# Last feed-forward: a list of the token of every slot and rows gathered by the loop, in place of rows scattered into zeroed sparse slots

### What is the reference?

```python
def _L1_ffn_ref(hidden_states, gate_w, gate_up_w, down_w):
    # H = 256, F = 1024, E = 8, TOP_K = 2
    x = hidden_states.reshape(-1, h)
    probs = softmax(x @ gate_w.T, axis=-1)
    topw, sel = jax.lax.top_k(probs, TOP_K)
    topw = topw / jnp.sum(topw, axis=-1, keepdims=True)
    combine = jnp.sum(one_hot(sel, E) * topw[..., None], axis=1)
    gu = jnp.einsum('th,efh->etf', x, gate_up_w)
    gate, up = (gu[..., :F], gu[..., F:])
    hact = up * gelu(gate)
    expert_out = jnp.einsum('etf,ehf->eth', hact, down_w)
    return jnp.einsum('eth,te->th', expert_out, combine)

x = x + _L1_attn_ref(_layernorm(x), ...)
x = x + _L1_ffn_ref(_layernorm(x), gate_w, gate_up_w, down_w)
```

### What was edited?

The tensor x_slots and its zeroing go. SyncE stores the normalized rows, with their weights and row numbers, in order of the tokens into x_rows, a DRAM tensor of 2049 rows whose row 0 is zero. Each token's rank within its expert is split into a tile and a row of that tile; GpSimd makes a one-hot of the row, scaled by the token's number, VectorE makes one of the tile, and 32 products on TensorE, summed in one PSUM tile, give the token of every slot (0 for a slot that has none). The loop's rows are then gathered from x_rows by indirect DMAs of GpSimd, four tiles ahead of its accumulating store: the first two in the routing stage, the others in the loop. The weights of four experts are loaded in the routing stage, those of the other four at the start of the loop. The layer norm's first group is followed by two groups rather than one, and the first rows of the experts' slots are summed in three doubling steps.

```diff
--- before.py
+++ after.py
...
         RC = sb("rc", [P, TPC, NX])
...
         ln = layer_norm_buffers(a)
         ln["mhalf"] = g["mhalf"]
@@ -1715,25 +1715,22 @@
 XE1 = D + 4
 
 
-VT_TILES = NE1 * TILES + 2 * TILES
-
-
 class SlotTables:
 
 
     def __init__(self, nc, a, XP, dram, out):
-        self.xs = nc.dram_tensor("x_slots", (VT_TILES * P, XE1), F32, kind="Internal").ap()
+        self.xr = nc.dram_tensor("x_rows", (1 + TOK, XE1), F32, kind="Internal").ap()
         self.router = a.sb("router_w", [P, KT, NE1])
         self.before = a.sb("before", [P, P])
         self.iota = a.sb("iota", [P, NE1])
-        self.base = a.sb("first_row", [P, NE1])
+        self.rows, self.row_no = a.sb("rows", [P, P]), a.sb("row_no", [P, TILES])
         self.tile_no = a.sb("tile_no", [P, SLOT_TILES])
         self.partition_no = a.sb("partition_no", [P, 1])
-        self.loaded, self.made, self.zeroed = a.sem("tables_loaded"), a.sem("zeros_made"), a.sem("slots_zeroed")
+        self.loaded, self.made, self.zeroed = a.sem("tables_loaded"), a.sem("zeros_made"), a.sem("spare_rows_zeroed")
         self.x_stored = [a.sem(f"x_stored{c}") for c in range(PASSES)]
         self.loads = [(self.router[:, :, :], dram["ffn1_rT"].rearrange("(k p) n -> p k n", p=P)),
                       (self.before[:, :], dram["before"]), (self.iota[:, :], dram["iota32"][:, 0:NE1]),
-                      (self.base[:, :], dram["first_row"]),
+                      (self.rows[:, :], dram["iota128"]), (self.row_no[:, :], dram["row_no"]),
                       (self.tile_no[:, :], dram["tile_no"].rearrange("a t -> (a t)").partition_broadcast(P)),
                       (XP[:, :, D + 3].unsqueeze(2), dram["row_no1"].unsqueeze(2)),
                       (self.partition_no[:, :], dram["partition_no"])]
@@ -1747,8 +1744,7 @@
         for dst, src in self.loads:
             sp.dma_start(dst, src).then_inc(self.loaded, 16)
         sp.wait_ge(self.made, 1)
-        sp.dma_start(self.xs.rearrange("(t p r) d -> p t (r d)", p=P, r=4),
-                     zeros[:, :].unsqueeze(1).to_broadcast([P, VT_TILES // 4, 4 * XE1])).then_inc(self.zeroed, 16)
+        sp.dma_start(self.xr[0:1, :], zeros[0:1, :]).then_inc(self.zeroed, 16)
         sp.dma_start(self.out[0:P, :], zeros[:, 0:D]).then_inc(self.zeroed, 16)
 
...
@@ -1767,15 +1763,22 @@
         W = sb("w_experts", [P, NE1 * WE])
 
 
-        carve = Carve(W[:, (NE1 - 1) * WE:NE1 * WE])
-        POS = sb("slots", [P, TOP, TILES], U32)
+        EARLY = NE1 // 2
+        carve = Carve(W[:, EARLY * WE:NE1 * WE])
+        XF = XP[:, :, :].rearrange("p t d -> p (t d)")
+        XS = XF[:, 3 * F1:3 * F1 + 2 * XE1].rearrange("p (i d) -> p i d", i=2)
+        LI = sb("token_of_slot", [P, SLOT_TILES], U32)
         E32 = sb("tile_expert", [1, SLOT_TILES], U32)
-        T32 = sb("tile_rows", [1, SLOT_TILES], U32)
         EF = sb("tile_expert_f", [P, SLOT_TILES])
         PN = pre.partition_no
-        xs = pre.xs
+        xr = pre.xr
         s_we = [sem(f"expert{e}_loaded") for e in range(NE1)]
-        s_sc = sem("rows_scattered")
+        s_xs = [sem(f"rows_gathered{i}") for i in range(2)]
+
+        def gather(pool, t):
+
+            pool.indirect_dma_start(XS[:, t % 2, :], None, xr, bass.IndirectOffsetOnAxis(ap=LI[:, t:t + 1], axis=0)
+                                    ).then_inc(s_xs[t % 2], 16)
 
         def load_expert(sp, e):
             gu = W[:, e * WE:e * WE + GU].rearrange("p (k n) -> p k n", k=KT)
...
@@ -1834,8 +1842,13 @@
             with nc.Block() as block:
                 @block.sync
                 def _(sp):
-                    for e in range(NE1 - 1):
+                    for e in range(EARLY):
                         load_expert(sp, e)
+                    rows = xr[1:1 + TOK, :].rearrange("(t p) d -> p t d", p=P)
+                    for c in range(PASSES):
+                        sp.wait_ge(s_xn, c * TPC + TPC)
+                        sp.wait_ge(s_wt, c + 1)
+                        sp.dma_start(rows[:, own(c), :], XP[:, own(c), :]).then_inc(s_xd, 16)
 
                 @block.tensor
                 def _(pe):
@@ -1864,6 +1877,16 @@
                         nc.tensor.matmul(pC[c % 2][:, 1], ONE[:, :], CN[:, own(c), :], start=True, stop=True
                                          ).then_inc(s_rk, 1)
 
+                    def token_list():
+
+                        for i in range(TOP):
+                            pe.wait_ge(s_oht, i + 1)
+                            for t in range(TILES):
+                                pe.wait_ge(s_ohp, TOP * t + i + 1)
+                                mm = nc.tensor.matmul(pT[0][0][:, 0:SLOT_TILES], OHP[:, i, t, :], OHT[:, i, t, :],
+                                                      start=(i == 0 and t == 0), stop=(i == TOP - 1 and t == TILES - 1))
+                        mm.then_inc(s_li, 1)
+
                     pe.wait_ge(pre.loaded, pre.all_loaded)
                     turn(0)
                     for c in range(PASSES):
@@ -1871,6 +1894,7 @@
                         if c + 1 < PASSES:
                             turn(c + 1)
                         ranks(c)
+                    token_list()
 
                 @block.vector
                 def _(dve):
...
                             ins = nc.vector.tensor_tensor(SX[:, i, own(c)], SL[:, own(c), :], OH[:, i, own(c)], ALU.mult)
                         step(ins)
                         for i in range(TOP):
-                            ins = nc.vector.tensor_reduce(PF[:, i, own(c)], SX[:, i, own(c)], AX.X, ALU.add)
+                            ins = nc.vector.tensor_reduce(RO[:, i, own(c)], SX[:, i, own(c)], AX.X, ALU.add)
                         step(ins)
-                        nc.vector.tensor_copy(POS[:, :, own(c)], PF[:, :, own(c)]).then_inc(s_pos, 1)
-
-                    moments(0, TPC)
+                        for i in range(TOP):
+                            ins = nc.vector.tensor_tensor(
+                                GH[:, i, own(c), :], RO[:, i, own(c)].unsqueeze(2).to_broadcast([P, TPC, TILES - 1]),
+                                TH[:, 1:TILES].unsqueeze(1).to_broadcast([P, TPC, TILES - 1]), ALU.is_ge)
+                        step(ins)
+                        for i in range(TOP):
+                            ins = nc.vector.tensor_reduce(HI[:, i, own(c)], GH[:, i, own(c), :], AX.X, ALU.add)
+                        step(ins)
+                        nc.vector.scalar_tensor_tensor(out=LO[:, :, own(c)], in0=HI[:, :, own(c)], scalar=-float(P),
+                                                       in1=RO[:, :, own(c)], op0=ALU.mult, op1=ALU.add).then_inc(s_lo, 1)
+
+                    moments(*GROUPS[0])
                     nc.vector.memset(ONE[:, :], 1.0)
-                    nc.vector.memset(TB[:, 0:1], 0.0)
-                    shift(1, 0, TPC)
-                    moments(TPC, TILES)
+                    nc.vector.memset(TB[:, 0, 0:1], 0.0)
+                    shift(1, *GROUPS[0])
+                    moments(*GROUPS[1])
                     for t in range(1, TILES):
-                        ins = nc.vector.memset(TH[:, t:t + 1], float(t * P))
-                    step(ins)
+                        nc.vector.memset(TH[:, t:t + 1], float(t * P))
+                    step(nc.vector.memset(CP[:, 0, :], 0.0))
+                    shift(2, *GROUPS[1])
+                    moments(*GROUPS[2])
                     dve.wait_ge(pre.loaded, pre.all_loaded)
-                    step(nc.vector.tensor_copy(CP[:, 0, :], pre.base[:, :]))
-                    shift(2, TPC, TILES)
+                    shift(3, *GROUPS[2])
                     for c in range(PASSES):
                         route(c)
                         weights(c)
-                        slots(c)
-                    step(nc.vector.tensor_tensor(CT[:, :], CP[:, TILES, :], pre.base[:, :], ALU.subtract))
+                        own_ranks(c)
                     step(nc.vector.tensor_tensor(
-                        NG[:, :, 1:TILES], CT[:, :].unsqueeze(2).to_broadcast([P, NE1, TILES - 1]),
+                        NG[:, :, 1:TILES], CP[:, TILES, :].unsqueeze(2).to_broadcast([P, NE1, TILES - 1]),
                         TH[:, 1:TILES].unsqueeze(1).to_broadcast([P, NE1, TILES - 1]), ALU.is_gt))
                     step(nc.vector.tensor_reduce(NT[:, :], NG[:, :, 1:TILES], AX.X, ALU.add))
-                    step(nc.vector.tensor_scalar(NT[:, :], NT[:, :], 1.0, None, ALU.add))
-                    nc.vector.tensor_scalar(LW[:, :], NT[:, :], -1.0, float(TILES), ALU.mult, ALU.add)
-                    for e in range(NE1):
-                        step(nc.vector.tensor_tensor(TB[:, e + 1:e + 2], TB[:, e:e + 1], NT[:, e:e + 1], ALU.add))
+                    step(nc.vector.tensor_scalar(TB[:, 0, 1:NE1], NT[:, 0:NE1 - 1], 1.0, None, ALU.add))
+                    for n in range(3):
+                        d = 1 << n
+                        nc.vector.tensor_copy(TB[:, n + 1, 0:d], TB[:, n, 0:d])
```

(106 more changed lines are left out.)

### What does the profiler show before the change?

How to read it: one execution, slowest core, us unless ns; L and a number is a source line. 1 busy time by engine, 2 the same in 40 slices (tenths; PEclk the granted TensorE clock), 3 DMA queues, 4 the chain that set the end, 5 groups by cost and what they waited for, 6 DMA issues and landing times. The chain is left out here.

```text
span 1805.2 us, 35953 instructions
## 1 busy us (share of the span) xinstructions
PE 1547.3 (86%) x12206; PEld 1139.4 (63%) x12207; DVE 940.4 (52%) x2564; ACT 753.5 (42%) x1668; POOL 601.3 (33%) x589
## 2 busy tenths in 40 slices
PE   5999761948999999999999997795469999999997
PEld 3655551837888878787878785464335665566554
DVE  2578753537575757676757573576412222222222
ACT  4664430436666666666666663552111111111111
POOL 3467513744333334342424241453601111111111
PEclk9999965969999999999999998896579999999999
DMA  7000056632222122121212121933941111111110
GB/s 228 27 3 2 2 146 226 196 117 73 60 59 59 58 58 63 53 67 50 73 44 73 44 74 32 386 116 124 400 173 24 21 23 21 23 21 23 20 23 12
DMA packets 118824, 148.91 MB, mean 82 GB/s; under 512 B 18754, under 2 KB 106946, under 8 KB 116674
## 3 DMA queue, kind: packets, MB, share of 16 engines
q1 hardware_dynamic: 108498, 129.74, 23.2%
q0 software_dynamic: 10224, 17.78, 4.3%
HBM read 99.88 MB, written 47.61 MB: 82 GB/s over the span
## 5 line engine op out<-in xcount | busy, mean ns | idle before, releaser
L1342 PE MATMUL L1x_pS<-L1x_ctx_t_parts,L1x_queries_to_context 128*128 128x258 f32 x1536 | 212.0, 288 | 13.2 <-DVE L1x_probs L1575 12.2
L1342 PEld LDWEIGHTS L1x_pS<-L1x_ctx_t_parts,L1x_queries_to_context 128*128 128x128 f32 x1536 | 197.2, 191 | 19.4 <-DVE L1x_probs L1575 8.5
L1342 PE MATMUL L1x_pM<-L1x_qt_parts,L1x_ctx_parts 128*128 128x512 f32 x768 | 196.5, 404 | 14.2 <-DVE L1x_qt_parts L1564 12.6
L1683 POOL TENSOR_TENSOR L1x_ctx_t_parts<-L1x_ctx_t,L1x_ctx_t_parts 128x514 fp32r<-128x514 f32 x64 | 76.6, 1197 | 388.4 <-ACT L1x_ctx_t_parts L1641 388.4
L2175 POOL DMA_INDIRECT out<-L1fe_y,L1fe_rows x39 | 60.6, 1555 | 428.0 <-DVE L1fe_y L2223 406.6
L2157 ACT ACTIVATE all_x<-L1fe_pG 128x512 f32<-128x512 f32 x78 | 46.6, 597 | 336.7 <-PE L1fe_pG L2104 336.7
L1342 PEld LDWEIGHTS L1x_pM<-L1x_qt_parts,L1x_ctx_parts 128*128 128x128 f32 x768 | 140.2, 188 | 54.5 <-DVE L1x_qt_parts L1564 17.6
L1654 ACT ACTIVATE L1x_pS<-L1x_pS,L1x_neg_max 128x257 f32<-128x257 f32 x256 | 114.8, 449 | 100.7 <-DVE L1x_neg_max L1557 94.5
L2127 PE MATMUL L1fe_pY<-L1f_w_experts,all_x 128*128 x624 | 144.9, 385 | 9.3 <-ACT all_x L2165 9.2
L2104 PE MATMUL L1fe_pG<-L1f_w_experts,all_x 128*128 x312 | 148.6, 599 | 1.2 <-DVE all_x L2185 1.2
L2104 PE MATMUL L1fe_pU<-L1f_w_experts,all_x 128*128 x312 | 149.4, 601 | 0.1
(11 more groups left out here) (257 smaller groups left out, 2909.8 us busy)
## 6 DMA issues: line engine op xcount, KB each, us to landing
x_slots<-L_zeros SPq DMA_DIRECT2D x1, 20800.0 KB, 56.0
L1x_ctx_t<-in_ctxT SPq DMA_DIRECT2D x64, 257.0 KB, 2.7
L1x_ctx<-in_ctx SPq DMA_DIRECT2D x64, 256.0 KB, 2.7
L1f_w_experts<-in_ffn_gu SPq DMA_DIRECT2D x8, 2048.0 KB, 20.1
L1x_ctx_last_rows<-in_ctx_last SPq DMA_DIRECT2D x64, 128.0 KB
L1f_w_experts<-in_ffn_d SPq DMA_DIRECT2D x8, 1024.0 KB, 17.3
x_slots<-L0fr_zeros SPq DMA_DIRECT2D x1, 6168.0 KB, 27.6
L0fe_xs<-x_slots SPq DMA_DIRECT2D x24, 257.0 KB, 3.1
```

Source lines behind the costliest of these rows:

```text
L1342: mm = nc.tensor.matmul(out, lhs(x), rhs(y), start=(first and n == 0), stop=(last and n == len(PARTS) - 1))
L1683: nc.gpsimd.tensor_tensor(CTr[:, i, 1, :, 0:SK], CT[:, :, :], CTr[:, i, 0, :, 0:SK].bitcast(F32), ALU.subtract).then_inc(s_ctl, 1)
```

### What were the times without the change?

| | |
|---|---|
| time, median of 3 runs (lowest to highest) | 1811.53 us (1811.32 to 1815.54) |
| the profiled execution's own time / its span | 1807.29 us / 1805.2 us |
| busy share of the span: PE / DVE / ACT / POOL | 86% / 52% / 42% / 33% |
| DMA of x_slots<-L_zeros (zeros) | 20800.0 KB, 56.0 us to landing |
| DMA share in 1128 to 1187 us / 1187 to 1250 us (layer L1a) | 0.98 / 0.06 |
| DMA share, granted TensorE clock in 1250 to 1323 us (routing) | 0.99, 0.50 |
| first product of the loop of 39 tiles starts | 1323.18 us |

### What happened to the run time?

Run time went down by 1.0%.

The changed kernel takes 1792.79 us (median of 4 runs, 1790.55 to 1794.51) against 1813.01 us (median of 4, 1811.32 to 1815.54) of the kernel before. The medians lie 20 us apart. The ratio is 0.9896, 95% interval 0.9879 to 0.9913, so by the ratio 19 us, or 16 to 22, are gained. The profiled execution took 1793.4 us with a span of 1791.5.

What follows compares the result with a forecast made beforehand. TensorE was taken to set the end from the last loop's first transpose. Small attention 9, routing 13, less 3 for expert loads, made 19 us off 1811.5: 1792 us, range 1780 to 1802.

Steps and rivals of the forecast that it cites:

- 9 us: Small attention: without the stream of zeros, 9 us of the 12 us between second and third pass come back.
- 13 us: Routing: list and gathers in place of the scatters bring the loop's first transpose to about 1308, 13 us earlier.
- a loss of 3 us: Loop's first tiles: four expert loads (12.6 MB) fall there, and a full DMA could stall the engines, costing 3 us.
- what starts the loop earlier comes off the time: Last loop: TensorE runs the 39 tiles almost without pause to the end, so an earlier start shortens the time.
- two one-hots of the tile: Routing: vector work begins about 1.5 us later than at 1288.00 and needs some 6 us to both.
- 32 products of the list take 8 us: Routing: priced from 16 router products of the same weight size in 3.56 us; the list stands at about 1303.
- the gathers with the stage's end: End of routing: two gathers at about 1.3 us each and the stage's end lead from about 1303 to 1308.
- The strongest way to the other side: Loop: gathers queued with GpSimd's accumulating stores arrive late, 39 tiles lose 1 us each, 1831 us; chance of slower 0.03.

### Why the prediction came out right, though its terms did not

Measured were 1792.8 us against 1792 predicted, 20 us gained against 19. The sum is right by terms that missed to both sides: of 9 us, 13 us and a loss of 3 us came 6.2, 8.0 and none, and 3.7 us that no term had. That they add up to 17.9 us where 19 were forecast is luck.

- **Predicted: TensorE sets the end from the loop's start, so what starts the loop earlier comes off the time.** Right. With the 32 products of the list made twice, the loop started 13.7 us later and the time rose by 10 to 12 us.
- **Predicted: without the stream of zeros the small attention gives back 9 us, from a second pass of 34.8 us against a third of 22.7.** The mechanism was right, the size was off: the stage became 6.2 us shorter (133.58 to 127.34). The second pass fell by 8.3 us, and the third rose from 22.67 to 24.15, so the difference between two neighbouring passes overstated the cost. In the three kernels with the whole stream the third took 22.65 to 22.71 us, in the other four 23.8 to 25.4: part of what the second lost, the third made up. With the stream alone put back the stage took 133.95 us again; with two fifths of it, over before PE reached the second pass's score products, 127.88.
- **Predicted: two one-hots of the tile 7.5 us after the point where the old final vector work began.** About right: counted from the routing's first transposes, both stood 39.6 us in, where 40.5 was forecast. The layer norm's new grouping gave nothing that shows: the last router products start 24.8 us in, against 24.3 before.
- **Predicted: 32 products of the list take 8 us, because 16 router products took 3.56 us. This is the step that failed.** They took 13.87 us. The row read for it says x16 where the code has eight products (four tiles by two halves of the width): each product of full float32 stands as two rows, and the list's 32 stand as x64. Eight in 3.56 us are 0.445 us each, and 32 of them 14.2 us; the row held the right answer. Made twice, the list cost 13.68 us more.
- **Predicted: the loop's first transposes 13 us earlier, 53 us after those of the routing stage.** They came 58.9 us after, 8.0 us earlier than before: the list was 5.9 us too long, the one-hots 0.9 us early, and the gathers with the stage's end took 6.3 us where 5 were forecast. Some 4 of the 8.0 came from the loads: the kernel before, with four instead of seven experts loaded in the routing stage, gained 3.9 us there, as its scatters landed in 2.8 us and not in 6.3 (medians of 32).
- **Predicted: 3 us lost as four expert loads fill the DMA in the first tiles.** No loss. DMA was full from 1323 to 1345 us and PE busy for 21.62 of the 22 us; with two loads in place of four there the loop was as long within 0.3 us. A full DMA does not cost TensorE time wherever it is full.
- **Not predicted: the loop itself 3.7 us shorter** (483.31 to 479.62, from its first transposes to the end). Between the starts of the first and the last GELU of the 39 tiles 2.9 us of it are gained. 1.2 are in the first tile (9.13 to 7.95 us), where the granted clock stayed at 0.50 for longer in before. The kernel before with four early experts has 7.95 too, without any list, so this is not TensorE warmed by the list's products; whether it is the moved loads, or the chance of one execution of before, is not shown. About 1.7 are spread: from the thirteenth tile on every second tile takes 12.02 us in before and 11.91 in after. The two kernels in which SyncE runs the loop and loads the slots have it, the five in which it does not, do not. SyncE's part and the place of TensorE's code in the program changed together, so which of them it was stays open. The other 0.8 us lie ahead of the first GELU and behind the last.

The main cause of the measured outcome is thus in two parts: the stream of zeros gone (6.2 us; 6.6 lost again with it alone put back), and the wait of the loop for the scatters and their landing replaced by a shorter one for a list (8.0 us, 3.9 of which moving the loads alone also gives). A third part, the loop shorter by 3.7 us, is measured, and its cause is open. Together they are 17.9 us; the medians differ by 20, and by the ratio to the kernel before 16 to 22 are gained.

The strongest way to the other side in the prediction, gathers that come late for each tile and 1831 us, did not occur: GpSimd issued each gather in 0.99 us, two tiles ahead of its use, and nearly all tiles took 11.90 to 11.93 us.

### What carries over to other kernels?

Before a count in a profile row becomes a price per product, count the products in the code: full float32 products stood as two each, and the list was priced at 8 us where it took 13.87. A long background stream that nothing waits for can still cost an engine time at one place. Here it cost 6 us where TensorE ran through tiny products, and the expert loads, as dense, cost nothing beside the loop's long ones; so look for a quiet place for it and measure there. If scatters are the last thing ahead of a barrier, take the bulk loads out from under them first: that gave half (3.9 of 8.0 us) of what the rewrite gave there.

### What was not expected of the hardware?

Under the full stream of zeros TensorE stopped, without waiting for data, at two places (0.6 to 0.9 and 5.05 to 5.33 us) that are 56 + 70 = 126 rows of products apart, each with a weight load of its own, so some 252 instructions; where the stream was gone, or over by then, the same second place shows 0.22 to 0.36 us or no wait. The Trainium skill, page "Runtime: NRT & Kernel Launch", section "Instruction fetch mechanics", has an engine's code refilled over a DMA queue of its own in blocks of 256 instructions. The distance is near to that; and the instruction queue moved four packets, 0.07 MB in all, from 1145 to 1185 us. That TensorE, under a full DMA, waited here for its next block is then a guess. The queue's own packets did not get longer (0.6% of the DMA time in before, 0.7% in after), so what delayed the block, if it was one, is not shown. The expert loads made the DMA as full beside the loop's long products, and there no such wait appeared.

The granted clock stayed at 0.50, TensorE's lower level of 1.2 GHz, while the list ran, though PE was busy without a gap. With the 32 products that list the tokens made twice it was 0.50 for all of 27.4 us, with 13.88 us for the first 32 products (39 columns, weights of 128 x 128) and 13.85 for the second.
